# Dummy products in TensorE's pauses around two feed-forwards and three attentions

## The diff under test

Groups of dummy products are put into TensorE's order: 5 (a = 0) or 8 (a = 1, 2) ahead of the transposed maxima of each attention's first half, 6 at the end of `ffn0`'s second half, 5 and 8 at the ends of `ffn1`'s halves, and 4 ahead of the projection of attention a = 1's second half, where the wait for the projection's input is also moved behind the waits for its bank. They write banks 2, 0 and 6. Together there are 44 of them.

```diff
-            def keep_warm(n):
+            def keep_warm(n, bank=6):
                 for _ in range(n):
-                    E.matmul(PSQ[6].rearrange("p (i t) -> p i t", i=4), ones_bf[:, :],
+                    E.matmul(PSQ[bank].rearrange("p (i t) -> p i t", i=4), ones_bf[:, :],
                              ones_bf[:, :].unsqueeze(1).broadcast_to([128, 4, 128]), start=True, stop=True)
...
             def shift_rows(a, b):
+                if b == 0:
+                    keep_warm(8 if a else 5, 2)
                 pe.wait_ge(*nst_ready.after(a, b))
...
             def project_out(a, b):
-                pe.wait_ge(*o_norm.after(a, b))
                 pe.wait_ge(*st_read.after(a, B - 1, NT * G - 1))
                 bank6_free(2 * a + 2, b)
+                if (a, b) == (1, 1):
+                    keep_warm(4)
+                pe.wait_ge(*o_norm.after(a, b))
...
             def ffn0(b):
...
                 down(8)
+                if b:
+                    keep_warm(6, 0)
...
             def ffn1(b):
...
                 down(15)
+                keep_warm(8 if b else 5, 0)
```

## What the kernel has to compute

```python
x = x + tanh(g_xattn[0]) * L0_xattn(ctx, ctx, layernorm(x))   # sampled keys
x = x + tanh(g_ffn[0])   * L0_ffn(layernorm(x))               # 2 shared + 16 routed experts, gelu
x = x + tanh(g_xattn[1]) * L1_xattn(layernorm(x), ctx, ctx)   # softmax(q k^T + bias) v Wo
x = x + tanh(g_ffn[1])   * L1_ffn(layernorm(x))               # 8 experts, silu(x w1) * (x w3) w2
x = x + tanh(g_xattn[2]) * L2_xattn(layernorm(x), ctx, ctx)   # relu on q, k, v and the output
x = x + tanh(g_ffn[2])   * L2_ffn(layernorm(x))               # quantised piecewise-linear gelu
x = x + tanh(g_xattn[3]) * L3_xattn(layernorm(x), ctx, ctx)   # masked
x = x + tanh(g_ffn[3])   * L3_ffn(layernorm(x))               # 8 experts, top 2, capacity
```

## Baseline

| what | value |
|---|---|
| median of 3 runs | 647.0 us (644.3 to 648.55) |
| profiled execution, its own time | 644.18 us |
| its span | 642.3 us, mean granted clock 0.935 |
| busy: TensorE, VectorE, ScalarE, GpSimd | 85%, 62%, 46%, 12% |
| chain that ended last | TensorE 67%, VectorE 20%, issue 5%, ScalarE 4% |
| granted clock in 172-176, 288-292, 336-340 us | 0.69, 0.70, 0.67 |
| granted clock in 340-344, 408-412, 468-472 us | 0.50, 0.50, 0.50 |
| granted clock in 248-252, 400-404 us (pauses too) | 1.00, 1.00 |

### One profiled run, no edit

How to read it: one execution, slowest core, us unless ns; L and a number is a source line. 1 busy time by engine, 2 the same in 40 slices (tenths; PEclk the granted TensorE clock), 3 DMA queues, 4 the chain that set the end, 5 groups by cost and what they waited for, 6 DMA issues and landing times.

```text
span 642.3 us, 7923 instructions
## 1 busy us (share of the span) xinstructions
PE 544.9 (85%) x2916; PEld 219.4 (34%) x2942; DVE 396.8 (62%) x757; ACT 298.3 (46%) x509; POOL 77.9 (12%) x88
## 2 busy tenths in 40 slices
PE   8989999979789997988986989356688887996996
PEld 3324444433244433333332333112333332343342
DVE  2977777777453537567556384978635227576465
ACT  3633314244534453443445646886152553552652
POOL 3000000114100001352350000000000000121023
PEclk9999999989999999998996999687779699999999
DMA  6697660191000000000000000000000000000000
GB/s 180 155 209 189 157 173 2 44 411 62 30 0 1 2 0 1 2 1 1 0 1 1 0 1 0 2 1 0 1 0 1 0 1 1 1 0 17 0 1 17
DMA packets 6200, 26.72 MB, mean 42 GB/s; under 512 B 1354, under 2 KB 2922, under 8 KB 4178
## 3 DMA queue, kind: packets, MB, share of 16 engines
q1 hardware_dynamic: 6162, 26.22, 14.3%
HBM read 25.53 MB, written 0.69 MB: 41 GB/s over the span
## 4 chain that ended last, share of the span: by engine, by line
PE 67%; DVE 20%; issue 5%; ACT 4%; DMA 1%; another core or an unknown queue 0%; POOL 0%; DVEq 0%; ACTq 0%; POOLq 0%
PE ps L571 8%; PE ps L573 8%; PE ps L572 8%; PE ps L921 4%; PE ps L931 4%; PE ps L674 3%; PE ps L934 3%; PE ps L922 3%; PE ps L585 2%; DVE early L2032 2%; PE ps L871 2%; PE ps L734 2%; PE ps L595 2%; PE ps L1059 2%; PE ps L879 2%
## 5 line engine op out<-in xcount | busy, mean ns | idle before, releaser
L1732 DVE TENSOR_TENSOR work<-work 128x512 bf16<-128x512 f32 x96 | 72.2, 755 | 43.6 <-ACT work L1604 31.3
L1604 ACT ACTIVATE work<-ps,f_sb 128x512 f32<-128x512 f32 x64 | 43.4, 687 | 46.3 <-PE ps L573 46.3
L2032 DVE TENSOR_REDUCE early<-ps 128x4 f32<-128x308 f32 x96 | 40.8, 476 | 29.5 <-PE ps L879 21.3
L571 PE MATMUL ps<-xn,arena 128*128 128x512 bf16 x126 | 49.9, 396 | 5.0 <-DVE work L2268 4.6
L573 PE MATMUL ps<-xn,arena 128*128 128x512 bf16 x125 | 49.1, 393 | 0.2
L572 PE MATMUL ps<-xn_lo,arena 128*128 128x512 bf16 x125 | 48.4, 387 | 0.4 <-issue 0.4
L1443 ACT ACTIVATE work<-ps 77x512 f32<-77x512 f32 x64 | 34.3, 589 | 26.1 <-PE ps L922 26.0
L1700 POOL TENSOR_TENSOR work<-work 128x512 f32<-128x512 f32 x28 | 38.4, 1373 | 55.6 <-DVE work L2218 53.8
L674 PE MATMUL ps<-work,early 78*32 78x512 bf16 x640 | 41.6, 380 | 3.3 <-DVE work L1824 2.9
L1663 POOL TENSOR_TENSOR work<-work 128x512 bf16<-128x512 f32 x24 | 25.0, 1041 | 158.7 <-DVE work L2268 129.3
L921 PE MATMUL ps<-work,early 128*77 128x512 bf16 x96 | 38.9, 405 | 2.9 <-ACT work L1432 2.7
(11 more groups left out here) (330 smaller groups left out, 1055.4 us busy)
## 6 DMA issues: line engine op xcount, KB each, us to landing
work<-i_rows SPq DMA_DIRECT2D x20, 640.0 KB, 5.8
arena<-f3big SPq DMA_DIRECT2D x1, 4096.0 KB, 21.9
arena<-f SPq DMA_DIRECT2D x1, 3076.0 KB, 11.8
f_sb<-f SPq DMA_DIRECT2D x1, 1160.0 KB, 7.6
arena<-att SPq DMA_DIRECT2D x1, 772.5 KB, 6.4
early<-f SPq DMA_DIRECT2D x1, 514.5 KB, 12.6
x<-xT SPq DMA_DIRECT2D x2, 256.0 KB, 3.4
outT<-x SPq DMA_DIRECT2D x2, 256.0 KB, 2.0
```

Of the source, the lines that this page charges most:

```text
L571: E.matmul(out, w, high(r), start=start, stop=False)
L1604: A.activation(hid2[:, n % 4, :], PSQ[n % 4], ACT.Relu, bias=F3("b1")[:, n:n + 1]).then_inc(relu3.sem, 1)
L1732: ins = V.tensor_tensor(out, src, high(src), ALU.subtract)
L2032: V.tensor_reduce(nmx[:, b, t, HG * g:HG * g + HG], score_bank(b, u)[:, 0:HG * M].rearrange("p (h m) -> p h m", h=HG), AX.X, ALU.max, nega ...
```

## Expected

TensorE was taken to be on the chain, its clock halved behind some short pauses. The terms made 7.9 us, of which three quarters, 6 us, were taken: 647 - 6 = 641 us, range 636.5 to 646.5 us.

## Measured

Change in run time: -1.5%.

The kernel with the change took 637.0 us in the median (635.33 to 638.46), the kernel before, run beside it, 645.65 us (644.03 to 648.55): a ratio of 0.985, 95% interval 0.981 to 0.989. (The ratios here, and the mean clocks and spans over several runs, leave disturbed runs out, the medians do not, so that a ratio can differ a little from the quotient of two medians.) It is faster by 1.5%: the time is inside the range given, but the larger chance had been put on less than 1%.

The account below looks back on a forecast made before the run.

Parts of the forecast that it names:

- the larger chance: Whole kernel: a time within 1% of before, given chance 0.52, against 0.44 for faster by over 1%.
- Attention three: Cold chain from 467 to 474 us in attention three: about 3 us expected back where the clock stays at 1.
- Attention two's start: In attention two, 1.6 us of query spreads and some 1 us of normalisation products expected back.
- Behind feed-forward one: After feed-forward one: eight spread products at 0.2 us each, 1.6 us expected back.
- Between the halves of feed-forward two: About 0.7 us net expected back, with granted clock 0.70 at 288 to 292 us.
- The delays that the dummies cause: Query projection about 1 us late, attention two's last projection 0.9 us; nearly all dummy time in idle time or mostly hidden.

## Review

### Why the size was missed

**The main cause of the outcome.** The dummy products keep TensorE's granted clock at its upper level (2.4 GHz) through pauses behind which it otherwise fell to the lower one (1.2 GHz). The number that shows it: with every dummy in its place but 8 columns wide instead of 512, the kernel took 645.1 us against 647.7 before, a ratio of 0.999 (0.995 to 1.002); with 512 columns it took 637.0 against 645.7 (0.985), and a second time 638.4 against 647.7 (0.987). Over 36 runs of the kernel before the mean granted clock was 0.929 and the span 644.5 us, over 8 runs with the change 0.952 and 635.9 us. That is some 91 and 61 us at the lower level (twice the missing share of the clock, times the span). In 82 runs of six versions the span grows by 0.32 us with each us of lower clock (a straight line through their spans and clocks, correlation 0.90), in the 36 runs of the kernel before alone by 0.36 us. By these slopes the 30 us less make an estimated 10 or 11 us, enough for the 9 that were measured. The Trainium skill, TensorE: Matmul & The Clock Gate, in the section "What's actually happening", says that the clock follows an activity monitor whose window is free-running and does not start anew with the kernel. The traces fit this without proving it, as the same six dummies behind feed-forward one left no, some 3 and some 7 us at the lower clock in three executions.

**Attention three, put at 3 us: right.** The eight dummies ahead of its maxima fill a pause of 2.33 us. The stretch from its scores to late in its second half took 55.8 and 55.4 us in two traces of the kernel before. It took 53.0 us in all three traces that have these dummies in full width, and 55.8 in the three others.

**Attention two's start, put at 2.6 us: nearly right, but it took a second group of dummies to keep the gain.** Its query spread and scores took 19.2 us in all three traces with the eight full-width dummies behind feed-forward two, and 21.5 or 20.0 us in the five without. In two executions without dummies ahead of attention two's maxima the clock fell behind these maxima instead: in the second trace of the kernel before (20.0 us here) and in the one with the dummies behind feed-forward two but none ahead of the maxima (19.2 us). The rest of attention two then took 44.5 us in place of 43.0. With eight full-width dummies ahead of the maxima the rest took 42.9 us in all four traces. Both parts together take 64.4 and 64.5 us before, 62.1 in both traces of the change, 63.6 with the eight dummies behind feed-forward two but none ahead of the maxima, and 62.9 the other way round. The prediction counted the latter at nothing, as no cold stretch followed that pause in the one trace it had.

**Behind feed-forward one, put at 1.6 us: too much.** The stretch took 19.6 and 19.8 us before, and 18.7, 19.6 and 21.4 us in three executions with the six dummies. They leave a pause of 0.88 us, the projection and one of 1.66 us, and in two of the three the clock fell all the same.

**Between the halves of feed-forward two, put at 0.7 us: nothing.** The stretch with feed-forward two took 142.5 us whether the clock behind the pause was 0.69 or 1. With the clock at 1 TensorE waited 1.55 us for VectorE some products later; at the lower one it reached the same product at the same time, without a wait. The prediction had not followed the cold products to this next wait.

**The delays that the dummies cause, expected to be hidden: right.** The query projection behind feed-forward two begins 1.1 us later than its surroundings and the last projection of attention two 0.9 us later, and neither moves what comes behind: the spread waits 1.89 instead of 2.87 us for VectorE, and the next layer norm's product is not shifted.

**The step that failed: to take one trace of the kernel before for the typical execution.** The prediction counted the cold stretches of one execution, took three quarters of their worth of 7.9 us, 6 us, and subtracted it from the median. Against that one execution 6 us was fair: apart from the input stage, the two traces of the change differ from it by 6.4 and 5.8 us, though partly by luck, as two of the four terms brought little or nothing. But that execution had a clock of 0.935 and a span of 642.3 us, where 36 runs of the same program had 0.929 and 644.5 us in the mean. The typical run of before holds cold time that this trace did not show, and by the clocks of the runs the change takes part of that away too. A second trace of before, at 0.931 and 645.4 us, was cold behind attention two's maxima and for longer in feed-forward four, 3.6 us more in the latter alone. So the forecast of 6 us was some 3 us short of the 8.7 and 9.2 us by which the medians differ, and the larger chance stood on the wrong side of 1%.

**What stays open.** Repeated and located are some 5 us, in attentions two and three. The other 4 us of the medians' difference are shown by the runs' clocks only, not by place; in the first pair of traces 2.1 us lay ahead of the first dummy, and in the second trace of the change they were gone. The 22 dummies behind feed-forwards one and two and ahead of attention three's maxima gained 8.9 us alone, the other 22 4.7 us, all of them 9.2. The intervals of these ratios (0.981 to 0.994, 0.990 to 0.996, 0.981 to 0.993) do not show that the parts gain more than their share. The stretch with feed-forward three took 69.6 to 69.8 us in the three traces that have only a part of the dummies in full width, and 70.9 to 71.7 in the five others: one cold stretch was missing there, at a place where no dummy stands. Why it was missing is not shown.

### What to carry to other kernels

Fill TensorE's short pauses on the chain with products nobody reads, where the wait behind them is longer than they are; expect less where more than one pause follows at once. A pause that one trace shows warm can be cold in the next: eight dummies ahead of such a one kept 1.5 us in the traces, though with this group and one other alone the kernel's time could not be told from that before (0.998, 0.995 to 1.002). Before a clock effect is priced, compare the traced execution's clock and span with those of the other runs; if it lies at their edge, its cold stretches are not the typical ones. A cold stretch is worth only what the next wait for another engine does not take back.

### What the runs showed of the hardware

A pause alone does not decide on the clock. Behind the same 2.21 us ahead of attention two's maxima it stayed at 1 in one execution of the kernel before and was 0.69 in the window at 352 us in another. Two versions that reached a place at nearly the same time had the same cold windows there: the kernel with the 8-column dummies ran 0.2 us behind the first trace of before from feed-forward one to late in attention three, with the same cold windows as it had. And 44 products of 8 columns, with their 44 weight loads, left the mean clock at 0.931 (10 runs), where 44 of 512 columns raised it from 0.929 to 0.952.
